# Pad rows in front of an expert's rows, written early, and list scatters in other portions

## The edit

`xlist` loses the 128 rows behind the last expert. Each expert's stretch of 4224 rows begins with 128 pad rows, and the running count `seen` starts at 1 in each of 128 partitions, so that every list's rows begin at row 128. The pads are then at fixed places: GpSimd makes `pad_row` at the start (in `list_row[0]`), and the sync engine writes them in four DMAs of eight experts each, two in step 1 and two in step 2. Routed tiles are counted back from a list's end, so its first tile begins in the pads; `end_tiles`, `own_tiles` and `place_tiles` work that out. Scatters now go by number: 4 in step 2, 14 in each of steps 3 to 7 (12 before), 20 in step 8, and 34 are left for the shared stage (48 before).

```diff
@@ -58,11 +58,12 @@
         xrow = nc.dram_tensor("xrow_scratch", [T, ROW // 2], f32, kind="Internal").ap()
-        xlist = nc.dram_tensor("xlist_scratch", [E * CAP + P, ROW // 2], f32, kind="Internal").ap()
+        xlist = nc.dram_tensor("xlist_scratch", [E * CAP, ROW // 2], f32, kind="Internal").ap()
         acc = [nc.dram_tensor(f"acc{n}_scratch", [T + P, H], f32, kind="Internal").ap() for n in range(ACCS)]
...
         x1_v = acc[0][0:T].rearrange("(b j p) h -> b p j h", j=TS, p=P)
+        xlist_pads = xlist.rearrange("(e c) w -> c e w", c=CAP)[0:P]
         acc1_tiles = acc[1][0:T].rearrange("(j p) h -> j p h", p=P)
@@ -119,10 +120,9 @@
         row_i = carve(ROUTED)[0:1].bitcast(i32)
-        pad_i = carve(E)[0:1].bitcast(i32)
         counts, tiles, tile_end = carve(E), carve(E), carve(E)
+        at_end, step_up = carve(E), carve(E)
         ended = [carve(E) for _ in range(2)]
-        pad_row = carve(ROW // 2)
         matched, share, token = carve(DEEP * K), carve(DEEP), carve(DEEP).bitcast(i32)
@@ -169,6 +169,7 @@
         list_row = [sb(f"list_row{n}", [P, ROW // 2], f32) for n in range(LISTS)]
+        pad_row = list_row[0][:, :]
         payload = sb("payload", [P, TS * (ROW // 2 - H)], f32)[:, :].rearrange("p (j w) -> p j w", j=TS)
...
@@ -282,11 +283,9 @@
-        def tiles_listed(b):
-
-            return range(3 * (b - 3), 3 * (b - 2)) if 3 <= b < NB else range(3 * (NB - 3), 3 * (NB - 3) + 5) if b == NB else range(0)
-
-        IN_WINDOW = tiles_listed(NB)[-1] + 1
+        LIST_FROM = [0, 0, 0] + [4 + 14 * n for n in range(NB - 2)] + [94]
+        FETCHED = [(LIST_FROM[b] + 7) // K for b in range(NB + 2)]
+        PAD_PARTS = 4
@@ -382,14 +381,13 @@
             row_at = [[sp.alloc_register(f"row_at{half}_{n}") for n in range(BATCH)] for half in range(2)]
-            pad_at = [sp.alloc_register(f"pad_at{n}") for n in range(4)]
             row_of = [0] * TILES
...
                 for n, r in enumerate(row_at[batch % 2]):
-                    row_of[NT + BATCH * batch + n] = sp.snap(r, min_val=0, max_val=E * CAP)
+                    row_of[NT + BATCH * batch + n] = sp.snap(r, min_val=0, max_val=E * CAP - P)
@@ -409,7 +407,7 @@
                             sp.wait_ge(*listed(j))
-                        sp.wait_ge(pads_listed, 16 * (E + 1))
+                        sp.wait_ge(pads_listed, 16 * PAD_PARTS)
                     if (t - NT) % BATCH == 0:
@@ -435,16 +433,16 @@
                     sp.wait_ge(*listed(j - LISTS))
+                if j == 0:
+                    sp.wait_ge(pads_listed, 16 * PAD_PARTS)
                 sp.wait_ge(xrow_stored, 16 * (j // TS + 1))
...
                 b = st.b
-                if b == 3:
-                    load_list(0)
                 if b >= 3:
-                    for j in tiles_listed(b)[1:3]:
+                    for j in range(FETCHED[b], FETCHED[b] + 2):
                         load_list(j)
@@ -462,10 +460,15 @@
                     sp.dma_start(x1_sb, xv[b]).then_inc(residual_loaded, 16)
-                if b >= 3:
-                    for j in tiles_listed(b)[3:]:
+                if b == 1:
+                    sp.wait_ge(pads_made, 1)
+                if b in (1, 2):
+                    for n in range(2 * b - 2, 2 * b):
+                        some = slice(n * E // PAD_PARTS, (n + 1) * E // PAD_PARTS)
+                        sp.dma_start(xlist_pads[:, some], pad_row.unsqueeze(1).to_broadcast([P, E // PAD_PARTS, ROW // 2])).then_inc(pads_listed, 16)
+                if b >= 2:
+                    for j in range(FETCHED[b] + 2 if b >= 3 else 0, FETCHED[b + 1]):
                         load_list(j)
-                    load_list(tiles_listed(b)[-1] + 1)
                 if st.after:
@@ -484,19 +487,12 @@
                 if t % 5 in (0, 2):
-                    j = IN_WINDOW + 1 + t // 5 * 2 + (t % 5) // 2
+                    j = FETCHED[NB + 1] + t // 5 * 2 + (t % 5) // 2
                     if j < NT:
...
                     sp.dma_start(acc1_tiles[t - 3], y_sb[(t - 3) % ROUND]).then_inc(y_kept[(t - 3) % ROUND], 16)
-                if t == 8:
-                    sp.wait_ge(pads_ready, 2)
-                    sp.dma_start(xlist[E * CAP:E * CAP + P], pad_row).then_inc(pads_listed, 16)
-                if 8 <= t < 8 + E // 4:
-                    sp.load(pad_at, pad_i[0:1, 4 * (t - 8):4 * (t - 7)])
-                    for r in pad_at:
-                        sp.dma_start(xlist[bass.ds(sp.snap(r, min_val=0, max_val=E * CAP), P)], pad_row).then_inc(pads_listed, 16)
                 n = late_tile(t - 1)
@@ -553,13 +549,17 @@
             nc.gpsimd.memset(one[:, :], 1.0).then_inc(route_made, 1)
-            nc.gpsimd.memset(seen[0][:, :], 0.0).then_inc(route_made, 1)
+            nc.gpsimd.memset(seen[0][:, :], 1.0).then_inc(route_made, 1)
             pool.wait_ge(setup_pool, 5)
...
+            nc.gpsimd.memset(pad_row, 0.0).then_inc(setup_pool, 1)
+            pool.wait_ge(setup_pool, 6)
+            nc.gpsimd.iota(pad_row[:, ID_AT // 2:ID_AT // 2 + 1].bitcast(i32), [[0, 1]], base=T, channel_multiplier=1).then_inc(pads_made, 1)
+
             def k_sum_product(b, c):
@@ -576,13 +576,13 @@
-            def list_rows(j, which=range(K)):
-
-                for k in which:
-                    if k == 0:
+            def list_rows(a, z):
+
+                for n in range(a, z):
+                    j = n // K
+                    if n % K == 0:
                         pool.wait_ge(list_loaded[j % LISTS], 16 * (j // LISTS + 1))
                         pool.wait_ge(dest_done, j // TS + 1)
-                    n = K * j + k
                     nc.gpsimd.indirect_dma_start(xlist[:, :], bass.IndirectOffsetOnAxis(ap=dest[:, n:n + 1], axis=0),
@@ -594,47 +594,44 @@
                 b = st.b
-                if b == NB:
-                    pool.wait_ge(prep_transposed, 9 * NB)
-                    nc.gpsimd.memset(pad_row, 0.0).then_inc(setup_pool, 1)
-                    pool.wait_ge(setup_pool, 6)
-                    nc.gpsimd.iota(pad_row[:, ID_AT // 2:ID_AT // 2 + 1].bitcast(i32), [[0, 1]], base=T, channel_multiplier=1).then_inc(pads_ready, 1)
-
                 def list_some(a, z):
-                    for n in range(a, min(z, K * len(tiles_listed(b)))):
-                        list_rows(tiles_listed(b)[n // K], [n % K])
+                    if b >= 2:
+                        list_rows(min(LIST_FROM[b] + a, LIST_FROM[b + 1]), min(LIST_FROM[b] + z, LIST_FROM[b + 1]))
                 if st.past:
                     number_rows(b - 2)
-                list_some(0, 3)
+                if b >= 3:
+                    list_some(0, 3)
                 if st.after:
                     root(0, b + 1)
-                list_some(3, 6)
+                if b >= 3:
+                    list_some(3, 6)
                 if st.now:
                     k_sum_product(b, 0)
-                list_some(6, 8)
+                if b >= 3:
+                    list_some(6, 8)
                 if st.before:
...
                     kv_sum_product(b, 0)
-                list_some(8, 9)
+                if b >= 3:
+                    list_some(8, 10)
                 if st.before:
...
                         nc.gpsimd.tensor_tensor(rows[:, part, H:2 * H], xn2[:, part], rows[:, part, 0:H], ALU.subtract).then_inc(split_done, 1)
-                list_some(9, 12)
+                list_some(10 if b >= 3 else 0, 13 if b >= 3 else 3)
                 if st.now:
...
                     kv_sum_product(b, 1)
-                list_some(12, 20)
+                list_some(13 if b >= 3 else 3, 20)
...
             number_rows(NB - 1)
-            for j in range(IN_WINDOW, NT):
-                list_rows(j)
+            list_rows(LIST_FROM[NB + 1], K * NT)
@@ -947,31 +944,33 @@
                 dve.wait_ge(counts_ready, 1)
-                link(v.tensor_copy(counts[:, :], psD[:, 0, 0:E]))
-                v.scalar_tensor_tensor(pad_i[:, :], iota_e[0:1, :], float(CAP), counts[0:1, :], ALU.mult, ALU.add).then_inc(pads_ready, 1)
-                link(v.tensor_scalar(tiles_i[:, :], counts[:, :], float(P - 1), None, ALU.add))
+                v.tensor_copy(counts[:, :], psD[:, 0, 0:E]).then_inc(counts_kept, 1)
+                dve.wait_ge(counts_kept, 1)
+                link(v.tensor_scalar(tiles_i[:, :], counts[:, :], -1.0, None, ALU.add))
+                link(v.tensor_scalar(tiles_i[:, :], tiles_i[:, :], P.bit_length() - 1, None, ALU.arith_shift_right))
...
                 v = nc.vector
-                link(v.tensor_scalar(tiles_i[:, :], tiles_i[:, :], P.bit_length() - 1, None, ALU.arith_shift_right))
                 link(v.tensor_copy(tiles[:, :], tiles_i[:, :]))
+                v.scalar_tensor_tensor(at_end[:, :], iota_e[:, :], float(CAP), counts[:, :], ALU.mult, ALU.add)
                 link(v.tensor_tensor_scan(tile_end[:, :], one[:, :].to_broadcast([P, E]), tiles[:, :], 0.0, ALU.mult, ALU.add))
```

(17 more changed lines are left out.)

## What the kernel has to compute

```python
x = x + attn(layernorm(x))     # 16 heads, linear attention with a decay:
#   q, k = elu(q) + 1, elu(k) + 1;  running sums of k*v and of k along the tokens
#   out = q * running_kv / max(sum(q * running_ksum), 1e-6) @ w_out
h = layernorm(x)
top_vals, top_idx = top_k(h @ router_w.T + router_b, 4)          # 32 experts
rw = softmax(top_vals) * 1.8
routed = sum over the 4 experts e: rw_e * ((silu(h @ gate_e.T) * (h @ up_e.T)) @ down_e.T)   # inner width 192
shared = (silu(h @ sg.T) * (h @ su.T)) @ sd.T
x = x + routed + shared
```

## Baseline

| | before |
|---|---|
| time, median of 3 (lowest to highest) | 776.36 us (774.18 to 777.54) |
| the profiled execution: its own time, its span | 776.28 us, 774.4 us |
| mean granted clock of TensorE | 0.922 |
| TensorE busy | 612.4 us (79%) |
| VectorE busy | 538.8 us (70%) |
| ScalarE busy | 359.3 us (46%) |
| GpSimd busy | 466.4 us (60%) |
| moved by DMA | 140.66 MB, mean 182 GB/s |

### Profiler output for the unedited kernel

The page is one execution under the profiler, slowest core; times in us unless marked ns, Lnnn a source line. Parts: engine busy times, 40 slices in busy tenths (PEclk is TensorE's granted clock), DMA queues, the critical chain, the costliest instruction groups (busy, mean ns, idle before and its releaser), DMA issues.

```text
span 774.4 us, 15382 instructions
## 1 busy us (share of the span) xinstructions
PE 612.4 (79%) x4457; PEld 436.3 (56%) x4457; DVE 538.8 (70%) x1931; ACT 359.3 (46%) x1008; POOL 466.4 (60%) x401
## 2 busy tenths in 40 slices
PE   4898784966879648767789999999999999999300
PEld 2555553554555445544557777777777777777200
DVE  2889897989889857655566666666666666666263
ACT  1543534352443414534455666556565565656200
POOL 3232347667676757755427777777777777777500
PEclk9999998999999767997999999999999999999855
DMA  9636274764836528999557777777777777776699
GB/s 301 223 108 184 87 213 127 216 181 146 255 101 211 194 94 263 317 359 331 180 141 135 135 133 136 134 128 139 130 138 131 131 133 136 134 136 108 121 412 382
DMA packets 122738, 140.66 MB, mean 182 GB/s; under 512 B 22370, under 2 KB 112002, under 8 KB 122626
## 3 DMA queue, kind: packets, MB, share of 16 engines
q1 hardware_dynamic: 89952, 97.42, 41.2%
q0 software_dynamic: 29184, 38.82, 26.8%
q10 hardware_dynamic: 3522, 3.44, 1.3%
HBM read 74.88 MB, written 65.02 MB: 181 GB/s over the span
## 4 chain that ended last, share of the span: by engine, by line
PE 53%; DVE 21%; DMA 8%; SPq 6%; issue 4%; ACT 4%; POOL 3%; POOLq 0%; ACTq 0%; DVEq 0%
PE psD L1168 12%; PE psK L1141 11%; PE psQ L1141 11%; PE psT L1111 5%; DVE W L826 2%; SPq L508 2%; DVE arena L799 2%; DMA acc_scratch<-arena 2%; DMA W<-acc_scratch 2%; DVE stats L780 2%; POOL xlist_scratch L586 2%; PE psT L1061 2%; DVE W L810 2%; DMA arena<-in_L_attn_x_dram 1%; PE psV L1155 1%
## 5 line engine op out<-in xcount | busy, mean ns | idle before, releaser
L649 POOL DMA_INDIRECT acc_scratch<-arena x160 | 248.5, 1553 | 98.3 <-DMA acc_scratch<-arena 34.5
L586 POOL DMA_INDIRECT xlist_scratch<-list_row,dest x128 | 131.5, 1028 | 65.8 <-DMA list_row<-xrow_scratch 33.3
L986 DVE COPY arena<-psT 128x512 f16<-128x512 f16 x192 | 81.4, 424 | 123.3 <-PE psT L1111 123.2
L1168 PE MATMUL psD<-W,arena 128*128 (+1 forms) x960 | 137.9, 275 | 1.5 <-DVE arena L982 1.1
L1141 PE MATMUL psK<-W,arena 128*128 (+1 forms) x576 | 113.0, 333 | 18.7 <-DVE arena L986 11.7
L1141 PE MATMUL psQ<-W,arena 128*128 (+1 forms) x576 | 113.6, 333 | 14.5 <-DVE arena L986 14.5
L1168 PEld LDWEIGHTS psD<-W,arena 128*128 128x128 f16 x960 | 94.3, 99 | 12.0 <-DVE arena L982 1.3
L1141 PEld LDWEIGHTS psK<-W,arena 128*128 128x128 f16 x576 | 55.1, 98 | 54.5 <-issue 15.5
L685 ACT ACTIVATE arena<-psD,arena 128x256 f32<-128x256 f32 x160 | 75.7, 473 | 19.2 <-PE psD L1168 1.1
L1141 PEld LDWEIGHTS psQ<-W,arena 128*128 128x128 f16 x576 | 54.7, 98 | 47.5 <-DVE arena L986 16.0
L1111 PE MATMUL psT<-ident,arena 128*128 128x128 f16 x768 | 75.5, 222 | 0.0
(11 more groups left out here) (163 smaller groups left out, 1230.2 us busy)
## 6 DMA issues: line engine op xcount, KB each, us to landing
arena<-xlist_scratch SPq DMA_DIRECT2D x160, 136.0 KB, 2.4
W<-acc_scratch SPq DMA_DIRECT2D x24, 512.0 KB, 13.1
acc_scratch<-arena SPq DMA_DIRECT2D x16, 512.0 KB, 4.9
arena<-in_w_late_dram SPq DMA_DIRECT2D x9, 640.0 KB, 6.2
arena<-in_L_attn_x_dram SPq DMA_DIRECT2D x10, 512.0 KB, 5.2
xlist_scratch<-arena SPq DMA_DIRECT2D x33, 136.0 KB
arena<-in_L_ffn_down_w_dram SPq DMA_DIRECT2D x23, 192.0 KB
list_row<-xrow_scratch SPq DMA_DIRECT2D x32, 136.0 KB, 5.3
```

Source lines behind the costliest of these rows:

```text
L586: nc.gpsimd.indirect_dma_start(xlist[:, :], bass.IndirectOffsetOnAxis(ap=dest[:, n:n + 1], axis=0), list_row[j % LISTS][:, :], None).then_ ...
L649: nc.gpsimd.indirect_dma_start(acc[t % ACCS][:, :], bass.IndirectOffsetOnAxis(ap=token[:, (t - NT) % DEEP:(t - NT) % DEEP + 1], axis=0), y ...
L986: nc.vector.tensor_copy(xT[t % 2].rearrange("p s c t -> p (s c t)"), psX[t % 2]).then_inc(xT_done, 1)
L1168: last = nc.tensor.matmul(psY[u], part[0:height], weights(t - 2, GUW + q * H, H, height), start=(n == 0), stop=(n == len(parts) - 1))
```

## Timing with the edit

The edit cost 1.1% of the run time.

The changed kernel takes 784.67 us (median of 10 runs, 782.41 to 788.72) against 776.15 us for the kernel before in the same comparison: ratio 1.0113, 95% interval 1.009 to 1.0136. It is slower by 8.5 us, and the time lies outside the range of 759 to 773.

A forecast was written before the change was run, and what follows sets the result against it. The shared stage was taken as held by the sync engine's queue and full DMA engines. From 776.4 us, minus 11 there, plus 1.5 for the attention steps, gave about 767 us, 8 times in 10 between 759 and 773.

The forecast's parts named there:

- the shared stage: 32 shared tiles before the routed tiles: seven rounds at 7.8 us instead of 9.7, bound 13 us, counted gain 11 us.
- the price of the attention steps: Attention steps: about 0 to 2 us for pad DMAs in steps 1 and 2, 1 us for fourteen scatters on GpSimd.
- The rival that the sync engine's stop was the cause: Follow-up rival, step 2: sync engine's pad wait sends weights 9 us late, or pad traffic slows it; no chance given.
- the wait for the last lists: End of the shared stage: this wait falls away but overlaps the ninth late-weight conversion, so nothing was added.
- The way to the other side: Six attention steps: scatters delay critical GpSimd work, pads delay weight loads and x1 stores; 15 us, 780 us; slower: 0.06.

## Afterwards

### Why the prediction was wrong

The prediction was 767 us, a gain of 9 us; measured were 784.67 us against 776.15 us, a loss of 8.5 us.

**The main cause of the loss.** In step 2 GpSimd has four scatters of the first list tile, three of them ahead of two products that TensorE and VectorE need. GpSimd works in order, and that tile could be fetched only when the pads had landed, as the pad rows lay in its buffer: GpSimd stood still for 16.6 us, and for 6 us of that no engine computed. Step 2 grew from 32.2 to 47.5 us. With these scatters moved behind the products, and nothing else, step 2 took 35.1 us and the kernel 777.15 us in place of 784.67. With the scatters left ahead, but the pads' DMAs issued behind the list tiles and the weights, and the pad rows in another list buffer, the kernel took 770.15 us, 1% less than before the change (ratio 0.9897). Both halves are needed for the loss of step 2: an in-order queue with a wait ahead of critical work, and 2.2 MB of transfers ahead of what it waits for. That GpSimd works in order stands in the Trainium skill too ("Perfetto Trace Analysis", under "Tensor Engine Instruction"): "ACT/DVE/GPSIMD are strict FIFO". GpSimd's timeline agrees: the product's input was ready at 99.7 us, and the product started at 115.79 us, when the third scatter had ended (115.76).

**The step that failed** was the price of the attention steps: 0 to 2 us for the pads, because the DMA engines were half busy there, and 1 us for fourteen more scatters, because GpSimd had 18 of 40 us free. Steps 1 and 2 cost 20.3 us. Both terms were read from averages of busy time, and both costs were waits of single transfers. The prediction asked how much time GpSimd had, and not what its first scatter would wait for; the diff shows that the first list tile waits for all pads and is fetched right behind them.

**The second term, step 1's 5.0 us,** is the load of x, which landed in 10.4 us in place of 5.5 beside the pads. With the pads issued behind the weights it landed in 5.6 us and step 1 took 33.3 us. The x load is ScalarE's and the pads are the sync engine's; their transfers met all the same. "DMA: Bandwidth & Descriptors" in the Trainium skill, under "Queues, rings and completion order", has both queues on the same 16 DMA engines, and this landing time agrees.

**The rival that the sync engine's stop was the cause** (it stood 11.1 us for the pads, so the weights went out late) did not hold. With the pad rows in another list buffer the sync engine did not stop, and the kernel still took 781.47 us, with GpSimd waiting 14.9 us. With the scatters behind the products, taking out this stop changed the time by 1.5 us (777.15 against 775.68 us), which is not clear of the noise.

**What was right** is the shared stage. It was said to be held by the sync engine's queue and the full DMA engines, with 7.8 us for a round of three tiles and a conversion of late weights as the floor, and 54.6 us for seven rounds. They took 54.4 us, each 7.8 us, down from 67.6 us: 13.3 us gained. The 11 us that were counted on were too few by 2; nothing was lost to late weights and stores of y. With the scatters in the old portions the rounds took 58.0 us, so 9.6 us came from the pads and 3.6 us from the portions. The pads took both their issues and their 4.5 MB with them, and no run tells which of the two had held the rounds. There the prediction was wrong in one point: it said that the wait for the last lists overlaps the ninth and last conversion and is worth nothing. With the old portions the sync engine stood 10.2 us for them, the stores of y behind it went out late, ScalarE waited 3.7 us for one, and the ninth conversion came 3.6 us later.

**The way to the other side** was named as 780 us, by delays of GpSimd's critical work and of loads of weights and x1 stores behind the pads. The direction was close: GpSimd's work was delayed, but by one wait and not by scatter time, and of the loads it was x and the list tile. Its chance of 0.06 was far too small, as the two rows of the diff that make the wait had not been followed.

**What stays open.** With the pads behind the weights and the scatters behind the products, steps 1 and 2 are as before the change, but steps 3 to 7 take 6.8 us more (176.7 against 169.9 us). The pads are one candidate: the list tile issued behind them landed after 11.1 us, VectorE waited 6.9 us for GpSimd in step 3, against 3.1 us before the change, and step 3 took 1.9 us more.

The portions of 14 scatters are the other candidate. A list tile has four scatters, so with 4 in step 2 and 14 in each step after it, the thirteenth scatter of steps 3, 5 and 7 is the first of a new list tile, and it stands right ahead of the second half's products. TensorE waits for such a product once in each of these three steps in all six kernels with portions of 14, and in none of these steps in the two with portions of 12. In step 7 of the changed kernel, PE's timeline, then GpSimd's:

```profile
288.68 3.43 PE L1260 MATMUL psD<-W 128*128 128x8 f32 x16 [4.10 <-POOL W L566]
```

```profile
286.37 0.96 POOL L586 DMA_INDIRECT xlist_scratch<-list_row,dest  x1 [3.73 <-DMA list_row<-xrow_scratch]
287.35 1.27 POOL L566 TENSOR_TENSOR W<-W 128x512 f32<-128x512 f32 x1
```

Step 7 took 32.6 to 33.2 us in the six kernels with 14 scatters per step, against 30.7 us before the change and 29.0 us with the old portions. Over steps 3 to 7 the sum does not come out as clearly: the changed kernel has these waits as well and took 169.5 us. The kernel that would settle it, the pads behind the weights with portions of 12, was not run.

### What to carry to other kernels

Before a transfer or an indirect DMA is moved into a stage because an engine has free time there, follow its first wait: what must have landed, what lies ahead of that in the queues, and what stands behind the waiting instruction on its own engine. Bulk writes that nothing needs soon go out behind the loads that the next step needs, and their source should not be a buffer that those loads use (the buffer alone was worth little here, 781.47 against 784.67 us). Then look at the loads of the step after that, which now stand behind the bulk. When a stage is bounded by one queue, count its floor from an undisturbed round, as that count held to 0.2 us here. And let a portion end where a buffer ends, or look at what stands behind the instruction that opens the next one.

### What the runs showed of the hardware

The wait in step 2 was followed by slow matmuls, through TensorE's clock. TensorE had no matmul from 102.3 to 117.1 us. The granted clock was 1.00, the 2.4 GHz level, to 104 us, and 0.50, the 1.2 GHz level, from 106 us on; it was still 0.50 up to 125 us, though matmuls had come back at 117.1, and 0.99 in the two us after that. Windows of the changed kernel:

```profile
104.00:106.00 2.00, 0.00 (x0) 0.00 (x0) 0.38 (x5) 0.00 (x0) 0.00 (x0) 0.64 1.11 361
106.00:125.00 19.00, 7.89 (x25) 5.72 (x26) 4.12 (x15) 1.71 (x3) 11.27 (x12) 0.50 0.69 223
125.00:127.00 2.00, 2.00 (x9) 1.11 (x8) 1.93 (x6) 0.53 (x2) 1.50 (x3) 0.99 0.09 35
```

So 16 matmuls of L1260 took 3.58 us and the four behind them 3.76 us. Where there was no such pause, with the scatters behind the products, the same instructions took about half, 1.92 and 1.96 us. That is 3.5 us of TensorE's time; how much of it reached the end of step 2 was not measured. PE's timeline in the changed kernel, then in that run:

```profile
117.11 3.58 PE L1260 MATMUL psD<-W 128*128 128x8 f32 x16 [14.76 <-POOL W L566]
120.55 3.76 PE L1175 MATMUL psQ<-W 128*128 128x512 f32 x4
```

```profile
101.42 1.92 PE L1261 MATMUL psD<-W 128*128 128x8 f32 x16
103.20 1.96 PE L1176 MATMUL psQ<-W 128*128 128x512 f32 x4
```

A small transfer's time went by what was sent just ahead of it: two list tiles of 136 KB landed in 2.2 us when sent after the pads had landed, in 4.8 us when sent right behind a 512 KB load of x, ahead of the weights and the pads, and in 11.4 us when sent right behind that load and 2.2 MB of pads.
